# Attention stages with the exponential two head groups ahead of the transposed probabilities, and the causal mask added on VectorE

**Profile.** One profiled execution on the slowest core, in us unless ns is written; L12 is line 12 of the kernel. 1 busy time (PEld: TensorE's weight loads), 2 busy tenths in 40 slices (PEclk: granted clock), 3 DMA queues, 4 the chain that ended last, 5 costly groups with the idle time before them and its releaser, 6 DMA issues. The chain is left out here.

```text
span 1283.4 us, 27098 instructions
## 1 busy us (share of the span) xinstructions
PE 929.0 (72%) x8080; PEld 714.4 (56%) x8111; DVE 819.2 (64%) x2209; ACT 711.0 (55%) x2761; POOL 353.2 (28%) x786
## 2 busy tenths in 40 slices
PE   3999999983800000689967999999999877877673
PEld 3777777762400000578856777777777634444372
DVE  4455555545899978765664666666666548787535
ACT  2777776754400000322227899999898647777543
POOL 2123333320000200410000354444445345555400
PEclk8999999997755555699998999999999779899887
DMA  6400000001431130200000000000000000000001
GB/s 162 117 2 0 0 0 0 0 2 33 39 49 30 23 58 1 66 1 1 0 0 1 2 2 0 0 0 0 0 0 1 2 1 1 0 0 0 1 1 33
DMA packets 29850, 20.09 MB, mean 16 GB/s; under 512 B 6960, under 2 KB 28352, under 8 KB 29552
## 3 DMA queue, kind: packets, MB, share of 16 engines
q1 hardware_dynamic: 27648, 17.22, 7.0%
q10 hardware_dynamic: 2144, 2.18, 0.7%
HBM read 15.18 MB, written 4.21 MB: 15 GB/s over the span
## 5 line engine op out<-in xcount | busy, mean ns | idle before, releaser
L413 ACT ACTIVATE plain_prob<-plain_psc,plain_negmax 128x128 f32<-128x128 f32 x512 | 184.2, 400 | 0.0
L413 ACT ACTIVATION_READ_ACCUMULATOR plain_prob<-plain_psc,plain_negmax 128x1 f32 x512 | 123.0, 240 | 0.0
L961 PE MATMUL dtw_hi_bank<-const_f_sb,dtw_enter 16*128 16x16 f32 x2 | 0.6, 366 | 157.5 <-PEq L906 157.5
L451 DVE TENSOR_REDUCE plain_negmax<-plain_psc 128x4 f32<-128x512 f32 x128 | 87.9, 687 | 38.7 <-PE plain_psc L270 38.6
L628 ACT ACT_TABLE_LOAD x3 | 3.8, 1283 | 180.1 <-PEq L958 168.6
L333 PE MATMUL plain_ppt<-const_f_sb,plain_prob 128*128 128x128 f32 x512 | 80.0, 280 | 23.7 <-DVE plain_prob L443 23.3
L413 ACT ACTIVATE rope_prob<-rope_psc,rope_negmax 128x128 f32<-128x128 f32 x256 | 90.7, 378 | 5.5 <-DVE rope_negmax L451 5.5
L413 ACT ACTIVATE causal_prob<-causal_psc,causal_negmax 128x128 f32<-128x128 f32 x256 | 90.9, 381 | 1.6 <-DVE causal_negmax L451 1.6
L443 DVE TENSOR_TENSOR plain_prob<-plain_prob,plain_share 128x512 f32<-128x512 f32 x128 | 88.9, 695 | 4.4
L425 ACT ACTIVATE plain_probT<-plain_ppt 128x512 f32<-128x512 f32 x128 | 78.9, 617 | 23.0 <-PE plain_ppt L333 22.7
L961 PEld LDWEIGHTS dtw_hi_bank<-const_f_sb,dtw_enter 16*128 16x128 f32 x2 | 0.5, 308 | 157.6 <-issue 157.6
(11 more groups left out here) (389 smaller groups left out, 2613.1 us busy)
## 6 DMA issues: line engine op xcount, KB each, us to landing
raw_L_attn_w_qkv<-in_L_attn_w_qkv_dram SPq DMA_DIRECT2D x3, 512.0 KB, 11.3
w_L_ffn_c_fc<-in_L_ffn_c_fc_dram SPq DMA_DIRECT2D x1, 1536.0 KB, 7.2
w_L_attn_w_qkv<-in_L_attn_w_qkv_dram SPq DMA_DIRECT2D x1, 1536.0 KB, 6.5
dist_dram<-dtw_a SPq DMA_DIRECT2D x4, 256.0 KB, 2.3
out_dram<-x_all SPq DMA_DIRECT2D x1, 1024.0 KB, 5.1
cost_dram<-dtw_cost SPq DMA_DIRECT2D x3, 258.0 KB, 4.0
dtw_here<-cost_dram SPq DMA_DIRECT2D x3, 258.0 KB
dtw_above<-cost_dram SPq DMA_DIRECT2D x3, 258.0 KB
```

Source lines behind the costliest of these rows:

```text
L413: ins = act.activation(prob[ge % 2][:, n * P:(n + 1) * P], psc[ge % 4][:, n * P:(n + 1) * P], ACT.Exp, bias=negmax[:, ge % 4, n:n + 1], ac ...
L451: dve.tensor_reduce(negmax[:, gm % 4, :], psc[gm % 4][:, :].rearrange("p (h k) -> p h k", h=4), AX.X, ALU.max, negate=True).then_inc(max_r ...
L961: pe.matmul(hi_bank[:, 0:NB], enter[:, :], consts["ident"][0:NB, 0:NB], start=True, stop=True).then_inc(hi_made, 1)
```

**Starting point.**

| | before |
|---|---|
| time, median | 1287.45 us |
| the profiled execution: its own time, span | 1285.22 us, 1283.4 us |
| mean granted TensorE clock | 0.876 |
| TensorE matmul busy (share of span) | 929.0 us (72%) |
| TensorE weight load | 714.4 us (56%) |
| VectorE | 819.2 us (64%) |
| ScalarE | 711.0 us (55%) |
| GpSimd | 353.2 us (28%) |

**Task.**

```python
# causal sublayer, with b = 16, n = 128
xn = (x - mu) / sqrt(var + 1e-05) * ln_gamma + ln_beta
q, k, v = split(einsum('bnd,ed->bne', xn, w_qkv), 3)        # 16 heads of 64
sim = einsum('bhid,bhjd->bhij', q * scale, k)
sim = where(triu(ones((n, n)), k=1), mask_value, sim)
attn = softmax(sim - max(sim, axis=-1), axis=-1)
out = einsum('bhij,bhjd->bhid', attn, v)
return einsum('bne,de->bnd', out, w_out) + b_out
# plain sublayer: the same without mask, 32 heads of 32, a layer norm after w_out
# rotary sublayer: q and k turned by position, 16 heads of 8, keys and values from ctx_1024
# after each sublayer: x = layernorm(x + sublayer(x))
```

**Patch.** The exponential of ScalarE and the normalisation of VectorE run one group further ahead (`ahead = 2`), the scores of TensorE two groups further. The probabilities get four buffers. The projections of a batch move to other slots, and the transposed input comes one batch earlier in the four-group stages; the rotary stage's keys and values get a semaphore each. The unrolled part at the start of each stage and that at its end are one and two bodies longer. In the causal stage the mask matmuls go; VectorE adds the float32 mask to the scores, from PSUM into the group's buffer of probabilities in SBUF, takes the maxima from there, and ScalarE's exponential reads and writes that buffer.

```diff
     last_post = 2 if kind == "plain" else 1
+    ahead = 2
     if rope:
-        ITEMS = [("q0", 1, 1), ("y", 2, -1), ("xt", 3, 2)]
+        ITEMS = [("q0", 1, 2), ("y", 2, -1), ("xt", 3, 3)]
     elif G == 4:
-        ITEMS = [("q0", 0, 1), ("k0", 0, 1), ("v0", 1, 1), ("q1", 1, 1), ("y", 2, -1),
-                 ("k1", 3, 1), ("v1", 3, 1), ("xt", 3, 2)]
+        ITEMS = [("q1", 0, 1), ("k1", 1, 1), ("v0", 1, 1), ("xt", 1, 2), ("y", 2, -1),
+                 ("q0", 3, 2), ("k0", 3, 2), ("v1", 3, 1)]
     else:
...
-        prob = pair("prob", [P, SPAN])
+        prob = [sb(f"prob{i}", [P, SPAN]) for i in range(4)]
...
         def bodies(eng, body):
-            for b in range(-2, 2):
+            for b in range(-3, 2):
                 body(b, b % 2)
-            with eng.Fori(1, NB // 2 - 1) as i:
+            with eng.Fori(1, NB // 2 - 2) as i:
                 for u in range(2):
                     body(i * 2 + u, u)
-            for b in range(NB - 2, NB + last_post):
+            for b in range(NB - 4, NB + last_post):
                 body(b, b % 2)
...
                         wait(pe, moved["q0"], b + 1)
-                        wait(pe, kv_ready if rope else moved["k0"], b + 1)
+                        wait(pe, k_ready if rope else moved["k0"], b + 1)
                     elif g == G // 2 and not rope:
...
                         wait(pe, moved["k1"], b + 1)
-                    wait(pe, prob_ready, t - 2)
+                    wait(pe, masked_ready if kind == "causal" else prob_ready, t - 2)
                     banks = [psc[g % 4], psc[g % 4 + 1]]
...
                         return
-                    causal = kind == "causal"
-                    if causal:
-                        for u in range(2):
-                            pe.matmul(banks[u][:, :], consts["ident_bf"], consts["mask_bf"], start=True,
-                                      stop=False, skip_group_check=True)
                     pair_heads = [heads_of(g), heads_of(g + 1)]
...
                             mm = pe.matmul(banks[u][:, n * P:(n + 1) * P], qT[p][r:r + dh, c * P:(c + 1) * P],
-                                           kT[p][r:r + dh, c * P:(c + 1) * P], start=not causal,
-                                           stop=True, skip_group_check=causal)
+                                           kT[p][r:r + dh, c * P:(c + 1) * P], start=True, stop=True)
                             if n == 3:
...
                         t = b * G + g
-                        bs = b + (g + 2) // G
+                        gs = g + 2 * ahead
+                        bs = b + gs // G
                         if g % 2 == 0 and exists(bs):
-                            score_pair(bs, (g + 2) % G, (p + (g + 2) // G) % 2, t + 2)
+                            score_pair(bs, gs % G, (p + gs // G) % 2, t + 2 * ahead)
                         for n, (k, slot, off) in enumerate(ITEMS):
...
                                 mm = pe.transpose(ppt[:, n * P:(n + 1) * P],
-                                                  prob[g % 2][:, n * P:(n + 1) * P],
+                                                  prob[g % 4][:, n * P:(n + 1) * P],
                                                   consts["ident"])
...
                             if rope and gv == 0:
-                                wait(pe, kv_ready, bv + 1)
+                                wait(pe, v_ready, bv + 1)
                                 wait(pe, zeros_ready, 2)
...
                         t = b * G + g
-                        be, ge = b + (g + 1) // G, (g + 1) % G
+                        be, ge = b + (g + ahead) // G, (g + ahead) % G
                         if exists(be):
-                            wait(act, max_ready, t + 2)
-                            wait(act, prob_turned, t)
+                            wait(act, max_ready, t + ahead + 1)
+                            wait(act, prob_turned, t + ahead - 3)
                             for n in range(4):
-                                ins = act.activation(prob[ge % 2][:, n * P:(n + 1) * P],
-                                                     psc[ge % 4][:, n * P:(n + 1) * P], ACT.Exp,
+                                ins = act.activation(prob[ge % 4][:, n * P:(n + 1) * P],
+                                                     (prob if kind == "causal" else psc)[ge % 4]
+                                                     [:, n * P:(n + 1) * P], ACT.Exp,
                                                      bias=negmax[:, ge % 4, n:n + 1],
...
                         t = b * G + g
-                        if exists(b):
-                            wait(dve, prob_ready, t + 1)
-                            dve.reciprocal(share[:, g % 4, :], total[:, g % 4, :]).then_inc(share_ready, 1)
-                            wait(dve, share_ready, t + 1)
-                            pr = prob[g % 2][:, :].rearrange("p (h k) -> p h k", h=4)
-                            dve.tensor_tensor(pr, pr, spread(share[:, g % 4, :], [P, 4, P]), op=ALU.mult)\
+                        bn = b + (g + ahead - 1) // G
+                        if exists(bn):
+                            gn, tn = (g + ahead - 1) % G, t + ahead - 1
+                            wait(dve, prob_ready, tn + 1)
+                            dve.reciprocal(share[:, gn % 4, :], total[:, gn % 4, :]).then_inc(share_ready, 1)
+                            wait(dve, share_ready, tn + 1)
+                            pr = prob[gn % 4][:, :].rearrange("p (h k) -> p h k", h=4)
+                            dve.tensor_tensor(pr, pr, spread(share[:, gn % 4, :], [P, 4, P]), op=ALU.mult)\
                                .then_inc(norm_ready, 1)
-                        bm = b + (g + 2) // G
+                        bm = b + (g + ahead + 1) // G
                         if exists(bm):
-                            gm = (g + 2) % G
-                            wait(dve, scores_made, t + 3)
-                            wait(dve, prob_ready, t - 1)
-                            dve.tensor_reduce(negmax[:, gm % 4, :],
-                                              psc[gm % 4][:, :].rearrange("p (h k) -> p h k", h=4),
-                                              AX.X, ALU.max, negate=True).then_inc(max_ready, 1)
+                            gm, tm = (g + ahead + 1) % G, t + ahead + 1
+                            wait(dve, scores_made, tm + 1)
+                            wait(dve, prob_ready, tm - 3)
+                            scores = psc[gm % 4][:, :].rearrange("p (h k) -> p h k", h=4)
+                            if kind == "causal":
+                                wait(dve, prob_turned, tm - 3)
+                                masked = prob[gm % 4][:, :].rearrange("p (h k) -> p h k", h=4)
+                                dve.tensor_tensor(masked, scores,
+                                                  consts["mask"].rearrange("p (o k) -> p o k", o=1)
+                                                  .broadcast_to([P, 4, P]), op=ALU.add).then_inc(masked_ready, 1)
+                                wait_alone(dve, masked_ready, tm + 1, dve_spare)
+                                scores = masked
+                            dve.tensor_reduce(negmax[:, gm % 4, :], scores, AX.X, ALU.max, negate=True)\
+                               .then_inc(max_ready, 1)
                         if exists(b) and g % 2 in PROBT_ON_VECTOR:
...
                 def body(b, p):
-                    if exists(b + 2):
-                        wait_alone(pool, made["xt"], b + 1, pool_spare)
-                        pool.tensor_copy(xin[p][:, :], xin_all[:, bass.ds((b + 2) * D, D)])\
+                    if exists(b + 3):
+                        wait_alone(pool, made["xt"], b + 2, pool_spare)
+                        pool.tensor_copy(xin[1 - p][:, :], xin_all[:, bass.ds((b + 3) * D, D)])\
                             .then_inc(xin_ready, 1)
...
                                            op=ALU.subtract).then_inc(parts_ready, 1)
+                    if rope and exists(b + 2):
+                        wait_alone(pool, scores_made, (b + 1) * G, pool_spare)
+                        pool.tensor_tensor(kT[p][:, :, :],
+                                           consts["kT_all"][:, bass.ds((b + 2) * P, P)]
+                                           .rearrange("p (o k) -> p o k", o=1).broadcast_to([P, 4, P]),
+                                           spread(consts["block_of"], [P, 4, P]), op=ALU.mult)\
+                            .then_inc(k_ready, 1)
                     if rope and exists(b + 1):
...
                         wait_alone(pool, pv_made, b * G, pool_spare)
-                        pool.tensor_tensor(kT[q][:, :, :],
-                                           consts["kT_all"][:, bass.ds((b + 1) * P, P)]
-                                           .rearrange("p (o k) -> p o k", o=1).broadcast_to([P, 4, P]),
-                                           spread(consts["block_of"], [P, 4, P]), op=ALU.mult)
```

(6 more changed lines are left out.)

**Estimate beforehand.** TensorE was taken to bound the causal stage, TensorE and ScalarE to be nearly full in the plain one, the loop of waits to pace the rotary one. 1287.45 - 13 - 10 - 12 + 2 gave about 1255 us, range 1238 to 1275.

**After the run.** Run time went down by 4.0%.

The kernel with the change takes 1234.02 us (median of four runs, 1232.64 to 1236.8) against 1287.38 us for the kernel before on the same chip: a ratio of 0.960, with a 95% interval of 0.9578 to 0.9623. It is 53.4 us faster, about 21 us more than forecast and just under the range. The profiled execution took 1232.64 us, its span is 1230.8 us.

A forecast was written before the change was run, and what follows sets the result against it.

The forecast's parts named there:

- the size of the plain stage: 10 us were counted: Plain stage: earlier exponentials end TensorE's wait for probabilities, 19 us at most; ScalarE's 90.78% lets perhaps half through, 10 us.
- The rotary stage: 12 us were counted: Rotary stage: earlier exponentials cut TensorE's wait for probabilities; other waits take over, so 12 us were counted.
- ceiling of 21 us: Rotary stage: the most the earlier exponentials could gain, from 13.1 us of TensorE waits in 100 over about 165 us.
- The causal stage: 13 us were counted: Causal stage: taking the mask matmuls off TensorE saves 14.7 us, of which 13 were kept.
- The mask's 0.46 us: Causal stage: TensorE time the mask matmuls cost per pair, between the product before them and the first score matmul.
- the 14.7 us: Causal stage: 32 pairs at 0.46 us of mask matmuls, all on the causal path.
- VectorE as the danger: Causal stage: VectorE's in-order queue, 58 us more, paces the scores; if half shows, about 1302 us; chance of slower 0.08.
- The run-in, counted as 2 us: Start of the three attention stages: one more batch of run-in costs about 2 us.

**Why the prediction was wrong in size.**

**The direction and its mechanism held.** The main cause of the gain is that ScalarE makes the exponentials two head groups before it copies the transposed probabilities, with scores and normalisation moved ahead to match: with the whole change except that lead the kernel took 1279.27 us, with it 1234.02, so without the lead 45 of the 53.4 us are missing. With one group of lead, a group's exponential, its normalisation on VectorE and its transposition on TensorE stood in line within one group's time, and TensorE waited 11.5 us in 200 for them in the plain stage. With two, that wait is gone.

**The step that failed is the size of the plain stage: 10 us were counted, 23.4 came.** The prediction took TensorE's wait for the probabilities, 5.8% of the stage or 19 us, as the most that could come, and halved it because ScalarE was already busy 90.78 us in 100. Both were wrong. ScalarE's other 9% was not needed as a reserve. In 200 us of the stage it stood 19.5 us in waits, more than half of them for the transposes that TensorE could not yet make:

```profile
ACT plain_probT L425 <- PE plain_ppt L333: 11.3, 19, 1.0
ACT plain_kT L375 <- PE plain_pmm L297: 4.8, 9, 0.5
ACT plain_v L375 <- PE plain_pmm L305: 3.4, 10, 0.3
```

After the change two of these rows are left:

```profile
ACT plain_probT L424 <- PE plain_ppt L331: 4.5, 11, 0.4
ACT plain_v L373 <- PE plain_pmm L302: 3.8, 11, 0.4
```

Its busy time rose to 96.23 in 100. TensorE went from 93.89 to 100.00. That is 6% of room by busy time, but its rows in 100 us went from 1036 to 1117, 7.8% more, and the stage's steady part became 24.1 us shorter, 7.3%; the step from one batch to the next fell from 20.8 to 19.2 us and stayed at 20.8 without the lead. So all of the wait came, and some 5 us that neither the wait row nor the busy time showed.

The Trainium skill says this in "Perfetto Trace Analysis", section "Identifying the Most-Contended Engine": matmul busy time is a poor measure of how near TensorE is to its roofline, since matmuls are pipelined, while for ScalarE occupancy is a fair one. This case agrees in that matmul busy time rose by less than the work done: over 200 us of the stage 2245 matmul rows stand in place of 2078, 8.0% more, matmul busy time rose from 188.40 to 199.85 us, 6.1%, and the weight loads' from 148.76 to 159.74, 7.4%.

**The rotary stage: 12 us were counted, 20.4 came, because a second gain was left out.** With one group of lead and all the rest of the change the stage took 173.9 us, with two 160.9, so the lead is worth 13.0 us (10 to 15, as other kernels with the same rotary code and two groups of lead took 159.3 to 164.2 us). That the 12 came so near is partly luck. Its ceiling of 21 us was read in a stretch that begins before the stage does; in 100 us inside the stage, before the change, TensorE's waits were these:

```profile
PE rope_ppt L333 <- DVE rope_prob L443: 16.4, 18, 1.1
...
PE rope_psc L258 <- DVE rope_qT L482: 4.8, 10, 0.6
```

The first row makes some 27 us of wait for the probabilities over the stage's 165 us, and about half of it came; other waits took over, as the prediction said: after the change TensorE stands 10.2 us in 100 for the exponentials to give back a score bank. The other 7.4 us (181.3 to 173.9) come from the rest of the change, most likely from the reordered work: the query projection was moved a batch earlier, and the keys' making was parted from that of the values. The second row, the wait for the queries that VectorE had turned, has left the list with one group of lead too. It could be seen before the change, and the diff's new order was given no term. Four buffers in place of two, alone, made no difference (a ratio of 0.9999, 0.9975 to 1.0022).

The Trainium skill says in "Perfetto Trace Analysis", section "Optimization Strategy", that a gap that repeats on the engine that should be full can mean too few buffers. Here more buffers alone did not close it: with four, in 80 us of the rotary stage TensorE waited 14.1 us for the probabilities, 12.6 before. One more group of lead, with the same four buffers, did.

**The causal stage: 13 us were counted, 11.1 came.** The mask's 0.46 us between the two products vanished as read. With the mask alone put back on TensorE the kernel took 1246.05 us, and the steady part of the causal stage 240.5 us in place of 229.1: 11.4 of the 14.7 us. Most of the rest may be a wait that grew: TensorE stands 3.2 us in 100 for the copy of the keys to free a bank, 1.9 with the mask on it, some 3 us over the stage. First the row with the whole change, then with the mask back on TensorE:

```profile
PE causal_pmm L284 <- ACT causal_kT L373: 3.2, 7, 0.5
```

```profile
PE causal_pmm L290 <- ACT causal_kT L379: 1.9, 6, 0.3
```

The prediction gave the lead no term in this stage. In the middle that was right: from one batch to the next the stage took 15.7 us before, 15.8 with the lead but the mask on TensorE, 15.0 with both. But the stage as a whole became only 1.8 us shorter with the mask moved and one group of lead, 0.9 us longer with the lead and the mask on TensorE, and 11.1 us shorter with both. The ends make the difference. With the change the first batch's output is there 39.8 us after the stage's first input copy, in place of 35.8 before; and the last two steps from batch to batch, which took 21.5 us before and 22.1 with one group of lead, take 15.9 with two.

**VectorE as the danger did not come true.** It was feared that its in-order queue would pace the causal scores, with a time of about 1302 us. It rose from 29.78 to 42.60 us of 60 and stayed under TensorE's 57.68.

**The run-in, counted as 2 us, nearly cancels.** From the first input copy to the first exponential the three stages became 4.1 us longer together, from the last exponential to the next stage 3.6 us shorter.

**Stages that were not touched added 2.3 us,** mostly the experts, whose first 39 us ran at a granted clock of 0.70, against 0.85 before. This does not come with the change: in another kernel that keeps all of it (with one matmul in three left out of the plain stage's value projection) they ran at 0.82.

**What to carry to other kernels.**

When engines hand one tile around a loop, look at how many handovers must fit into one step of the in-order programs: in the plain stage here a lead of one more step was worth all of the wait and some 5 us more, in the rotary stage about half of it, because another wait took over. Where the other engine of the loop is nearly full, ask what its idle time is waiting for before halving the gain. Take a wait row as an estimate, not as the most that can come; read it in a stretch that lies wholly inside the stage; and give each reordered item of the diff its own wait row. With two engines full, relieving one alone bought nothing here: after this change, neither 12.8 us less on TensorE nor 10 us less on ScalarE made the plain stage shorter.

**What was unexpected of the hardware.**

The granted clock at the ends of a stage differs between kernels that are close to each other. With 12.8 us of matmuls left out of the plain stage, its first 20 us had a granted clock of 0.67 against 0.82, and its last 26 us 0.87 against 0.98; the stage was no shorter (307.4 us against 305.9). That less TensorE work lowers the clock is not shown: with all of TensorE's work kept and one copy moved from ScalarE to VectorE, the clock was 0.76 and 0.93 in the same stretches.

A stage that is the same instruction for instruction can move by some 3 us through the clock at its start. The first 39 us of the experts' stage after the change, and then the same before it:

```profile
521.00:560.00 39.00, 35.53 (x173) 31.00 (x174) 22.84 (x91) 10.64 (x16) 18.76 (x14) 0.70 0.19 54
```

```profile
531.00:570.00 39.00, 33.51 (x186) 29.06 (x187) 25.60 (x97) 11.86 (x18) 18.95 (x14) 0.85 0.19 55
```

TensorE stands on its lower level, 1.2 GHz, for a larger part of them after the change: 173 matmul rows in place of 186 are done in the same time. The experts' stage took 118.6 us with the change, from its first transposition to the start of its last output row, and 115.1 before. The other five kernels here have the same experts' stage: with 0.82 to 0.86 in the first 39 us it took 114.9 to 116.5 us, with 0.71 it took 118.5. The time goes with the clock, and not with the change.
